# Cross-attention and quantised feed-forward layer: transposing the quantised inner activations by DMA instead of on TensorE

**Trace summary.** The page is one execution under the profiler, slowest core; times in us unless marked ns, Lnnn a source line. Parts: engine busy times, 40 slices in busy tenths (PEclk is TensorE's granted clock), DMA queues, the critical chain, the costliest instruction groups (busy, mean ns, idle before and its releaser), DMA issues.

```text
span 1060.1 us, 18013 instructions
## 1 busy us (share of the span) xinstructions
PE 977.5 (92%) x6001; PEld 673.9 (64%) x6038; DVE 850.3 (80%) x1398; ACT 736.3 (69%) x1288; POOL 527.8 (50%) x636
## 2 busy tenths in 40 slices
PE   2569999999999999999999999779999999999997
PEld 2459998767767776776776675335555555555553
DVE  4767874688887888888788887679998898989886
ACT  4586763667777777776777777447777777777775
POOL 0032330254455445445545544747777666777763
PEclk9769999999999999999999999889999999999999
DMA  8955677755555555765555544000111111011100
GB/s 303 330 178 160 220 234 232 204 166 173 175 174 158 179 167 169 203 184 163 167 176 172 171 136 127 34 27 21 41 41 41 41 41 39 22 41 41 40 31 30
DMA packets 73273, 139.14 MB, mean 131 GB/s; under 512 B 8478, under 2 KB 31774, under 8 KB 72958
## 3 DMA queue, kind: packets, MB, share of 16 engines
q1 hardware_dynamic: 73182, 137.99, 41.9%
HBM read 97.99 MB, written 42.43 MB: 132 GB/s over the span
## 4 chain that ended last, share of the span: by engine, by line
PE 84%; ACT 5%; issue 4%; DVE 3%; DMA 2%; SPq 1%; POOL 1%; DVEq 0%; ACTq 0%; POOLq 0%
PE banks L745 16%; PE banks L556 10%; PE banks L595 9%; PE banks L797 7%; PE banks L632 7%; PE banks L619 7%; PE banks L523 7%; PE banks L728 7%; PE banks L549 5%; PE banks L644 2%; PE banks L788 2%; PE banks L483 2%; PE banks L583 1%; ACT v_t L936 1%; PE banks L512 1%
## 5 line engine op out<-in xcount | busy, mean ns | idle before, releaser
L1423 DVE TENSOR_REDUCE neg_max<-banks 100x2 f32<-100x724 f32 x256 | 233.8, 913 | 99.5 <-PE banks L595 96.6
L1168 POOL TENSOR_TENSOR psum<-probs 128x800 f32<-128x800 f32 x64 | 122.7, 1917 | 242.4 <-PE banks L644 222.6
L957 ACT ACTIVATE probs<-banks 128x800 f32<-128x800 f32 (+1 forms) x192 | 161.4, 840 | 78.3 <-PE banks L619 77.6
L1217 POOL TENSOR_TENSOR hw_sb<-h_sb,lnw_sb 128x512 f32<-128x512 f32 x100 | 141.4, 1433 | 40.1 <-DVE h_sb L1561 40.1
L595 PE MATMUL banks<-k_st,q_st 105*100 105x362 f32 x512 | 140.7, 356 | 10.6 <-DVE neg_max L1423 7.9
L1175 POOL TENSOR_TENSOR psum<-psum,probs 128x800 f32<-128x800 f32 x64 | 121.6, 1900 | 13.0 <-ACT probs L957 4.5
L595 PEld LDWEIGHTS banks<-k_st,q_st 105*100 105x100 f32 x512 | 72.6, 167 | 61.8 <-DVE neg_max L1423 36.0
L619 PE MATMUL banks<-q_st,k_st 105*128 105x400 f32 (+1 forms) x384 | 102.6, 349 | 1.7 <-ACT probs L957 1.6
L745 PE MATMUL banks<-gate_t,xq_t 128*128 128x512 bf16 x387 | 95.4, 384 | 5.1 <-DVE rden L1432 2.6
L745 PE MATMUL banks<-up_t,xq_t 128*128 128x512 bf16 x389 | 97.5, 383 | 0.6
L1432 DVE RECIPROCAL rden<-banks 128x100 f32<-128x100 f32 x128 | 97.9, 769 | 0.0
(11 more groups left out here) (171 smaller groups left out, 2155.7 us busy)
## 6 DMA issues: line engine op xcount, KB each, us to landing
k_st<-k_scratch SPq DMA_DIRECT2D x64, 297.0 KB, 3.4
ctx_sb<-in_ctx_dram SPq DMA_DIRECT2D x64, 256.0 KB, 2.9
q_st<-q_scratch SPq DMA_DIRECT2D x64, 250.0 KB, 3.1
k_scratch<-k_hi SPq DMA_DIRECT2D x64, 181.0 KB, 2.8
ctx_sb<-in_ctx_dram SPq DMA_DIRECT2D x32, 210.0 KB, 3.6
q_scratch<-q_hi SPq DMA_DIRECT2D x8, 800.0 KB, 3.7
q_scratch<-q_lo SPq DMA_DIRECT2D x8, 800.0 KB, 6.3
q_st<-q_scratch SPq DMA_DIRECT2D x64, 100.0 KB, 2.2
```

Source lines behind the costliest of these rows:

```text
L957: nc.scalar.activation(probs[0:k, t, 2 * h * QCOL:2 * (h + 1) * QCOL].rearrange("p (g q) -> p g q", g=2), st_bank[0:k, :, 0:QCOL], ACT.Exp ...
L1168: nc.gpsimd.tensor_tensor(psum2[0:TILE_N[0], part], probs[0:TILE_N[0], 0, part], probs[0:TILE_N[0], 1, part], ALU.add).then_inc(s["psum_ha ...
L1217: nc.gpsimd.tensor_tensor(hw_sb[:, part], h_sb[:, i % 2, part], lnw_sb[:, part], ALU.mult).then_inc(s["f_hw"], 1)
L1423: nc.vector.tensor_reduce(neg_max[0:S, h, :, SHIFT_AT + r], sq_bank[0:S, :, 0:KP], AX_X, ALU.max, negate=True).then_inc(s["max_done"], 1)
```

**Old kernel.**

- measured time: 1061.71 us
- the profiled execution's own time, and its span: 1061.9 us, 1060.1 us
- TensorE (PE) busy over the span: 977.5 us, 92%
- VectorE (DVE) busy: 850.3 us, 80%
- ScalarE (ACT) busy, of it copies of the transposed halves (50): 736.3 us, 50.3 us
- chain that ended last: down product, L797: 7% of the span
- 256 KB store of a block's output (25), issue to landing: 2.0 us
- 256 KB load of a block of x (25), issue to landing: 2.8 us

**Task.**

```python
x = x + xattn(layernorm(x), ctx_2048, ctx_2048, mask, Wq, Wk, Wv, Wo)   # x: 32 x 100 x 512, ctx: 32 x 361 x 512
x = x + ffn(layernorm(x), w_gate, w_up, w_down, ln_weight)

def bit_linear(x, w):                       # activation_quant: 8 bit, one scale a row; weight_quant: -1, 0, 1
    return einsum('bsh,oh->bso', activation_quant(x), weight_quant(w))

def ffn(x, w_gate, w_up, w_down, ln_weight):            # inner width 2048
    h = silu(bit_linear(x, w_gate)) * bit_linear(x, w_up)
    h = rms_norm(h, ln_weight)
    return bit_linear(h, w_down)
```

**Change tried.** The transposes of `hq_sb` and ScalarE's copies are left out. SyncE issues two DMAs a block with `transpose=True`, one for each half, from `hq_sb` to `hq_t`, ahead of the load and the store of its loop. Each half has a semaphore of its own. The down product waits for the DMA; VectorE waits for the previous block's DMA before it overwrites `hq_sb`; the DMA waits for the previous block's down product. The wait of the second gate product, which shared a bank with the transposes, becomes one for the reader of that bank.

```diff
@@ SyncE
+            def transpose_hidden(i, half):
+                if not 0 <= i < NTT:
+                    return
+                sp.wait_ge(s["f_hq"], 2 * i + half + 1)
+                after(sp, s["f_down"], i)
+                sp.dma_start(hq_t[:, half * (FB // 2):(half + 1) * (FB // 2), :], hq_sb[:, half * F // 2:(half + 1) * F // 2],
+                             transpose=True).then_inc(s[f"f_hqt{half}"], 16)
...
             for i in range(NTT):
+                transpose_hidden(i, 0)
+                transpose_hidden(i, 1)
                 if i + 3 < NTT:
                     load_tile(i + 3)
                 store_tile(i)
@@ TensorE
                 elif q == 1:
-                    after(pe, s["f_hqt_put"], 2 * (i - 1))
+                    after(pe, s["f_h"], FQ * (i - 1) + 3)
...
-            def transpose_hidden(i, half):
-                if not 0 <= i < NTT:
-                    return
-                pe.wait_ge(s["f_hq"], 2 * i + half + 1)
+            def down(i, half):
+                if not 0 <= i < NTT:
+                    return
+                pe.wait_ge(s[f"f_hqt{half}"], 16 * (i + 1))
                 if half == 0:
                     after(pe, s["f_out"], i)
-                else:
-                    pe.wait_ge(s["f_h"], min(FQ * (i + 1) + 3, FQ * NTT))
-                for c in range(FB // 2):
-                    n = half * (FB // 2) + c
-                    last = nc.tensor.transpose(bf[HT_AT[half]][:, c * P:(c + 1) * P], hq_sb[:, n * P:(n + 1) * P],
-                                               ident_bf[:])
-                last.then_inc(s["f_hqt"], 1)
...
                 up(i, 2)
-                transpose_hidden(i - 1, 0)
                 up(i, 3)
                 project_out(i + 2)
-                transpose_hidden(i - 1, 1)
                 down(i - 1, 0)
@@ ScalarE
-            def save_hq(i, half):
-                if not 0 <= i < NTT:
-                    return
-                act.wait_ge(s["f_hqt"], 2 * i + half + 1)
-                after(act, s["f_down"], i)
-                nc.scalar.copy(hq_t[:, half * (FB // 2):(half + 1) * (FB // 2), :].rearrange("p c q -> p (c q)"),
-                               bf[HT_AT[half]]).then_inc(s["f_hqt_put"], 1)
@@ VectorE
                 dve.wait_ge(s["f_hround"], 2 * i + half + 1)
-                after(dve, s["f_hqt"], 2 * (i - 1) + half + 1)
+                after(dve, s[f"f_hqt{half}"], 16 * i)
```

More of the change, by code:

```diff
@@ L276, in xattn_ffn @@
             f_inv f_qx f_gsc f_xn2 f_xq f_xqt f_xqt_put f_gate f_silu f_up f_h f_hw f_sq f_ms f_hr f_hmax f_hclip f_hinv
-            f_hs f_dsc f_hround f_hq f_hqt f_hqt_put f_down f_out f_stored0 f_stored1""".split()
+            f_hs f_dsc f_hround f_hq f_hqt0 f_hqt1 f_down f_out f_stored0 f_stored1""".split()
         s = {n: whole.enter_context(nc.semaphore(n)) for n in names}
@@ L717, in _ @@
             UP_AT = (2, 4, 5, 2)
-            WO_AT, XT_AT, HT_AT, DOWN_AT = 1, 6, (3, 5), 3
+            WO_AT, XT_AT, DOWN_AT = 1, 6, 3
             def project_out(i):
@@ L776, in up @@
                 wide_product(UP_AT[q], up_t, q, "f_up")
-            def transpose_hidden(i, half):
-                if not 0 <= i < NTT:
-                    return
-                pe.wait_ge(s["f_hq"], 2 * i + half + 1)
-                if half == 0:
-                    after(pe, s["f_out"], i)
-                else:
-                    pe.wait_ge(s["f_h"], min(FQ * (i + 1) + 3, FQ * NTT))
-                for c in range(FB // 2):
-                    n = half * (FB // 2) + c
-                    last = nc.tensor.transpose(bf[HT_AT[half]][:, c * P:(c + 1) * P], hq_sb[:, n * P:(n + 1) * P],
-                                               ident_bf[:])
-                last.then_inc(s["f_hqt"], 1)
             def down(i, half):
@@ L794, in down @@
                     return
-                pe.wait_ge(s["f_hqt_put"], 2 * i + half + 1)
+                pe.wait_ge(s[f"f_hqt{half}"], 16 * (i + 1))
+                if half == 0:
+                    after(pe, s["f_out"], i)
                 for c in range(half * FB // 2, (half + 1) * FB // 2):
@@ L1036, in _ @@
             GATE_AT = (6, 5, 0, 7)
-            XT_AT, HT_AT = 6, (3, 5)
+            XT_AT = 6
             def split_attn(i):
@@ L1104, in tile @@
                 squares(i, 0)
-                save_hq(i - 1, 0)
                 squares(i, 1)
-                save_hq(i - 1, 1)
                 split_attn(i + 3)
```

**After the run.** The kernel now needs 0.99% less time.

The kernel takes 1051.84 us after the change (median of four runs, 1050.33 to 1053.16), beside 1062.56 us for the kernel before on the same chip. The ratio is 0.9901, with a 95% interval of 0.9877 to 0.9925: faster by 10.7 us. The profiled spans are 1051.4 and 1060.1 us, 8.7 us apart.

What follows compares the result with a forecast made beforehand. TensorE was taken to set the feed-forward pace, with VectorE not far behind. TensorE's -23 us, VectorE's +5 and the last block's +2 summed to -16 us, so 1046 us, range 1036 to 1140 us.

Steps and rivals of the forecast that it cites:

- TensorE's 0.9 us a block, less 0.2 us kept back by VectorE: Feed-forward blocks: TensorE saves 0.9 us each, 23 us in all; VectorE's gaps keep back 0.2 us each, 5 us.
- ScalarE's two copies of 1.0 us: Feed-forward block: ScalarE loses two copies of about 1.0 us, but it is not the limit.
- The transfers are hidden: Between quantised halves and down product: transfers estimated at 3 to 6 us have 7.4 and 6.1 us of room.
- The slow case of the prediction: Loop through the second transfer: a 10 us transfer makes blocks of 17 us, kernel about 1130 us; chance of slower 0.38.
- 25 blocks: Feed-forward stage: the saving of 0.9 us and VectorE's 0.2 us were counted in all 25 blocks, 23 and 5 us.
- The end of the last block: Last feed-forward block: nothing hides the transfers, so two or three us come back; 2 us entered the sum.
- The predicted -16 us: Whole kernel: the sum of -23, +5 and +2 us, giving 1046 us; chance of faster by over 0.3% 0.54.

**Why the prediction was right, and where its sum was off.**

**The main cause.** The kernel is 10.7 us faster because sixteen 128 x 128 transposes a block left TensorE, which set the pace of most of the feed-forward stage. A block there went from 14.27 to 13.57 us. From 900 to 1000 us, in the middle of that stage, the chain of work that ended last, followed back from the last instruction, is TensorE's products for over 99% before the change, and mostly VectorE's operations after it. With sixteen spare transposes put back on TensorE, and the DMA transposes and ScalarE's lighter load kept, a block took 14.35 us and the kernel 1066.23 us, more than the 1061.23 us of the kernel before beside it.

**TensorE's 0.9 us a block, less 0.2 us kept back by VectorE: right.** The prediction read 0.45 us from each group of transposes and expected VectorE to become the limit. With VectorE's maximum over the hidden activations reading only half of its columns, 1.07 us less work a block, a block fell from 13.57 to 13.40 us, the kernel took 1044.59 us, and TensorE's products alone made up the chain again. So TensorE gave up 14.27 - 13.40 = 0.87 us, and VectorE keeps back 0.17 us of it.

**ScalarE's two copies of 1.0 us are worth nothing: right.** ScalarE was busy 76% of the middle of the stage before and 61% after; with the spare transposes on TensorE it stayed at 62% while the whole gain was gone.

**The transfers are hidden: right, and they are shorter than was estimated.** The estimate was 3 to 6 us. They mostly land in 2.7 us, the slowest in 4.4, beside 2.0 us for a plain 256 KB store, and are there about 2.5 us before they are wanted. The Trainium skill, in Advanced Engine Details and Errata, section X-Bar Transpose (TRN2), says that "TRN2 transpose DMAs are as fast as regular DMAs"; the trace agrees roughly for the landing, 2.7 us lying between the 2.0 us of the store and the 2.8 us of a load of the same size. The slow case of the prediction, in which a loop through the second transfer sets the pace, needed more than 6 us. With each half transposed twice in a row the kernel took 1054.06 us, 2.2 us more, and nearly every block kept its pace, though TensorE then waited for transfers six times between 760 and 1000 us, 3.4 us in all.

**"25 blocks": the step that was mis-sized.** The prediction took 0.7 us from every block, about 18 us in all. VectorE's add of the output ends a block; from that of the first block to that of block 22 the traces show 12.7 us, which is 18 steps of 0.70 us out of 21. The first two steps were 13.55 and 13.57 us before the change too, the third 14.06: VectorE was 96.7% busy in the first two and set the pace. It still does 3.25 us of the attention's work in the stage's first block (from 700.42 us on), so it probably starts late and catches up; that reason was not tried. The trace before held this stretch, and with it the floor that the change would run into. Busy times of the kernel before, in those first blocks (columns: stretch, length, PE, PEld, DVE, ACT, POOL, clock, DMA share, GB/s):

```profile
729.00:755.00 26.00, 25.84 (x147) 14.83 (x148) 25.14 (x42) 19.88 (x28) 19.30 (x30) 1.00 0.12 42
```

The next two blocks, up to that of block 24, gained 1.3 us together.

**The end of the last block: the second mis-sized term.** The prediction allowed two or three us for transfers with nothing to hide behind, and used 2. It measured 4.1 us: the last output add came 10.97 us after the one before it, in place of 6.90. TensorE stood idle for 6.6 us until the transfer landed, its granted clock was 0.78 on average in that time and 0.50 (1.2 GHz) at the start of the last down product, whose sixteen matmuls took 5.52 us; they had taken 3.63 us before. With TensorE kept busy by spare products in the wait, the clock stayed at 1.00 and the sixteen took 3.62 us (one run, 1049.75 us). So about 1.9 us of the 4.1 are the clock, which the prediction had left out. Another 1.6 us are the transfer: from the first quantised half to the first matmul it took 3.42 us in place of 1.79, as the first transfer landed only after 3.3 us. The last 0.5 us came before it: the first half was quantised that much later after the add of the block before. The Trainium skill, in TensorE: Matmul & The Clock Gate, Part 1: The HAM clock gate, says that the throttled state is the default and that activity releases it; the trace agrees, with 0.50 after the idle stretch and 0.98 for the last eight of the products.

**The sum.** From the first output add to the last the change is -12.7 - 1.3 + 4.1 = -9.9 us. Ahead of it the profiled run after is 1.2 us later, in code that the change doesn't touch, which gives the 8.7 us between the profiled spans (1060.1 and 1051.4 us). The predicted -16 us had the right sign and the right mechanism, with too many blocks counted and too short an end. Both errors make the gain look too large, so neither hid the other.

**What to carry to other kernels.**

Look in the trace before for a stretch where the runner-up engine already sets the pace: its step there (13.55 us here) is the floor, read without any model. Count the blocks at which the relieved engine really was the limit, not the loop's trip count. A DMA transpose with slack in the pipeline cost no time there, but at the end of the pipeline its latency was exposed, and the matmuls that followed the idle wait ran at the lower clock as well.

**What the runs showed of the hardware.**

- A transposing transfer of 128 x 1024 bf16 holds SyncE's queue for 1.23 us, where a plain store of the same 256 KB shows 0.34 us; it lands after 2.7 us in most cases, and after 3.0 to 4.4 us in twelve of 50. A second one right behind it is issued about 1.3 us later.
- The transposes move in small packets: 126,070 packets after in place of 73,273, for 13.1 MB more, which is about 250 bytes each. The DMA share of the stage rose from 0.11 to 0.29 at 75 GB/s, and slowed nothing that the trace shows: a block's load lands in 2.9 us after and 2.8 before, its store in 2.0 us in both.
